# A selective-scan tower: the scanned states weighed by C on channel partitions and summed by TensorE

## The edit

The three tiles of a group are now 64 channels of both states each. C is stored to device memory as rows and each row is loaded back spread over 64 partitions (`c_wide`). After the scan GpSimd multiplies two tiles of a group by `c_wide`, VectorE the third, whose scan stays in PSUM. TensorE then multiplies each 128 by 128 block of the weighed states, as weights, with `fold` (two stacked identities of 64 columns) and adds up all 24 tiles of a sequence in PSUM (`add_up`), together with three further terms that are added as matmuls with the identity (`add_term`). ScalarE writes the first state's half of each `w` from group 3 on, GpSimd the second state's half, and ScalarE copies the sum out. `turn`, `accumulate`, `products`, `add_products` and `merge` are gone. The core of the diff:

```diff
+    TG = D // DH
     TILES = GROUPS * TG
-    VR, WR, AR, ER = 3, 4, 6, 6
-
-    BY_ACT = (3, 5, 8, 10, 12, 13)
-    PRODUCTS_AT = (12, 18, 27, 33, 39, 42)
-    JOIN = GROUPS - 1
+    VR, WR, AR, ER, CR = 3, 4, 8, 9, 4
+    LAG = 5
+
     LO, HI = 0.0001, 10.0
...
-        w = sb("w", [P, WR, JB, TG, P])
+        w = sb("w", [P, WR, JB, TG, 2, DH])
...
-        prod = sb("prod", [P, 2, JB, D])
+        c_wide = sb("c_wide", [P, CR, S])
+        c_rows = nc.dram_tensor("c_rows", [BATCH, N, S], f32, kind="Internal").ap()
...
+        def v_bank(tile):
+
+            group, r = divmod(tile, TG)
+            return pre[1][:, 1, :] if r == TG - 1 and group % 2 else v_ps[:, r, :]
+
+        def y_of(j):
+
...
-            for half in range(2):
-                js = slice(half * JB // 2, (half + 1) * JB // 2)
-                first = eng.tensor_tensor(w[:, slot, js, 0:2, :], s[b][:, js, 0:P].unsqueeze(2).broadcast_to([P, JB // 2, 2, P]),
-                                          of_states[:, js].broadcast_to([P, JB // 2, 2, P]), ALU.mult)
-            if group == 0:
...
-            return eng.tensor_tensor(w[:, slot, :, 2, :].rearrange("p j (a d) -> p j a d", a=2),
-                                     s[b][:, :, P:D].unsqueeze(2).broadcast_to([P, JB, 2, DH]),
-                                     of_states.broadcast_to([P, JB, 2, DH]), ALU.mult)
...
+            return eng.tensor_tensor(w[:, group % WR, :, q], s[b][:, :, q * DH:(q + 1) * DH].unsqueeze(2).broadcast_to(shape),
...
+        def write_w_state(eng, group, a):
+
+            b, g = divmod(group, GROUPS)
+            return eng.tensor_tensor(w[:, group % WR, :, :, a], s[b][:, :, :].rearrange("p j (q d) -> p j q d", q=TG),
+                                     bc[b][:, :, 2 * g + a:2 * g + a + 1].unsqueeze(3).broadcast_to([P, JB, TG, DH]), ALU.mult)
...
+        FRONT_AT = {("act", -6): (("sum_squares", 1),),
+                    ("act", -5): (("start_acc", 0),),
...
-                    ("pe", 4): (("turn_lnd", 1),),
-                    ("pe", 7): (("add_neighbours_last", 0),),
-                    ("pe", 10): (("add_neighbours_last", 1),)}
+                    ("pe", 6): (("turn_lnd_last", 0), ("turn_lnd_last", 1)),
+                    ("pe", 9): (("turn_lnd_last", 2),),
+                    ("pe", 10): (("add_neighbours_last", 0),),
+                    ("pe", 13): (("add_neighbours_last", 1),),
+                    ("pe", 8): (("add_start", 0),),
+                    ("pe", 12): (("add_h0", 0),),
+                    ("pe", 16): (("add_skip", 0),),
+                    ("pe", 32): (("add_start", 1),),
+                    ("pe", 35): (("add_h0", 1),),
+                    ("pe", 37): (("add_skip", 1),)}
...
+            def store_c(b):
+                sp.wait_ge(dtbc_done, b + 1)
+                sp.dma_start(c_rows[b], bcdtT[b][N:2 * N, :]).then_inc(c_stored[b], 16)
+                sp.wait_ge(c_stored[b], 16)
+
+            def widen_c(group):
+                b, g = divmod(group, GROUPS)
+                slot = group % CR
+                if group >= CR:
+                    sp.wait_ge(weighed_by_pool, (TG - 1) * (group - CR + 1))
+                    sp.wait_ge(weighed_by_dve, group - CR + 1)
+                for a in range(2):
+                    load(c_wide[a * DH:(a + 1) * DH, slot, :], c_rows[b, 2 * g + a:2 * g + a + 1, :].broadcast_to([DH, S]), c_in[slot])
+
+            store_c(0)
+            for group in range(CR):
+                widen_c(group)
+            store_c(1)
+            for group in range(CR, BATCH * GROUPS):
+                widen_c(group)
+
             for b in range(BATCH):
                 for half in range(2):
...
                 after(pool, v_ready, TG * (group - WR + 1))
-                write_w(nc.gpsimd, group).then_inc(w_ready, 1)
+                if group in W_ALL_BY_POOL:
+                    write_w_state(nc.gpsimd, group, 0)
+                write_w_state(nc.gpsimd, group, 1).then_inc(w_ready, 1)
...
+            def weigh_states(group):
+
+                c_loaded(pool, group)
+                for r in range(TG - 1):
+                    tile = TG * group + r
+                    pool.wait_ge(scanned, tile + 1)
+                    pool.tensor_tensor(e[:, tile % ER, :], e[:, tile % ER, :], c_wide[:, group % CR, :],
+                                       ALU.mult).then_inc(weighed_by_pool, 1)
...
-            def products(group):
...
+            def build_w(group):
                 b, g = divmod(group, GROUPS)
-                after(act, prod_added, products_before(group))
-                for half in range(2):
-                    act.wait_ge(eT_ready, 2 * group + half + 1)
-                    for j in (2 * half, 2 * half + 1):
-                        for nn in range(2):
-                            n = N + 2 * g + nn
-                            last = nc.scalar.mul(prod[:, nn, j, :], e_ps[:, j, nn * D:(nn + 1) * D], bc[b][:, j, n:n + 1])
-                    last.then_inc(prod_ready, 1)
+                if g == 0:
+                    act.wait_ge(s_done, b + 1)
+                after(act, v_ready, TG * (group - WR + 1))
+                for j in range(JB):
+                    last = nc.scalar.mul(w[:, group % WR, j, :, 0], s[b][:, j, :].rearrange("p (q d) -> p q d", q=TG),
+                                         bc[b][:, j, 2 * g:2 * g + 1])
+                last.then_inc(w_by_act, 1)
+
+            def copy_y(b, half):
+                nc.scalar.copy(acc[b][:, 2 * half:2 * half + 2, :].rearrange("p j d -> p (j d)"),
+                               e_ps[:, half, 0:2 * D]).then_inc(y_copied, 1)
...
-                after(dve, eT_ready, 2 * (tile // TG - ER // TG + 1))
-                nc.vector.tensor_tensor_scan(e[:, tile % ER, :], v_ps[:, tile % VR, :], abar[:, tile % AR, :], 0.0,
-                                             ALU.add, ALU.mult).then_inc(scan_done, 1)
-
-            def accumulate(group, half):
-
-                b, g = divmod(group, GROUPS)
...
-                        so_far = skip[b] if joins and nn == 0 else acc[b]
-                        nc.vector.scalar_tensor_tensor(acc[b][:, j, :], e_ps[:, j, nn * D:(nn + 1) * D],
-                                                       bc[b][:, j, n:n + 1], so_far[:, j, :], ALU.mult,
-                                                       ALU.add).then_inc(acc_step, 1)
+                if r < TG - 1:
+                    after(dve, summed, tile - ER + 1)
+                nc.vector.tensor_tensor_scan(e[:, tile % ER, :] if r < TG - 1 else v_bank(tile), v_bank(tile),
+                                             abar[:, tile % AR, :], 0.0, ALU.add, ALU.mult).then_inc(scanned, 1)
+
+            def weigh_states(group):
+
+                tile = TG * group + TG - 1
+                c_loaded(dve, group)
+                after(dve, summed, tile - ER + 1)
+                dve.wait_ge(scanned, tile + 1)
+                nc.vector.tensor_tensor(e[:, tile % ER, :], v_bank(tile), c_wide[:, group % CR, :],
+                                        ALU.mult).then_inc(weighed_by_dve, 1)
...
+                dve.wait_ge(summed, BATCH * TILES)
                 for j in of_half(half):
-                    last = nc.vector.bn_stats(stat3[:, j, :], acc[LAST][:, j, :])
+                    last = nc.vector.bn_stats(stat3[:, j, :], y_of(j))
...
             def weigh(tile):
...
+                group, r = divmod(tile, TG)
+                if group == 0:
+                    pe.wait_ge(first_w_ready, r + 1)
+                elif r == 0:
+                    pe.wait_ge(w_ready, group)
+                    if group not in W_ALL_BY_POOL:
+                        pe.wait_ge(w_by_act, by_act(group))
+                if tile == 2 * TG - 1:
+                    pe.wait_ge(soft_done, 2 * BATCH)
+                if r < TG - 1:
+                    after(pe, scanned, tile - TG + 1)
+                else:
+                    after(pe, weighed_by_dve, group - 1)
+                for j in range(JB):
+                    cols = P + 1 if j < JB - 1 else P
+                    last = nc.tensor.matmul(v_bank(tile)[:, j * P:j * P + cols], w[:, group % WR, j, r].rearrange("p a d -> p (a d)"),
+                                            bidiag[:, 0:cols], start=(j == 0), stop=(j == JB - 1), skip_group_check=True)
+                last.then_inc(v_ready, 1)
...
+            def add_up(tile):
+
                 b, k = divmod(tile, TILES)
                 group, r = divmod(tile, TG)
...
+                    pe.wait_ge(k_fold, 1)
...
+                if r < TG - 1:
+                    pe.wait_ge(weighed_by_pool, (TG - 1) * group + r + 1)
+                else:
+                    pe.wait_ge(weighed_by_dve, group + 1)
+                for j in range(JB):
+                    last = nc.tensor.matmul(y_of(j)[:, r * DH:(r + 1) * DH], e[:, tile % ER, j * P:(j + 1) * P], fold[:, :],
+                                            start=(k == 0 and j % 2 == 0), stop=(k == TILES - 1 and j % 2 == 1),
```

(149 more changed lines are left out.)

223 lines of the change are left out of this document (95 added, 128 removed).

## What the kernel has to compute

```python
bc = x @ W_bc
B_sel, C_sel = (bc[..., :n], bc[..., n:])
delta = jax.nn.softplus(x @ W_dt @ W_dtp + b_dt)
...
half = 0.5 * dE * A
denom = 1.0 - half
A_bar = (1.0 + half) / denom
B_bar = jnp.sqrt(dE) * B_sel[:, :, None, :] / denom
x_prev = jnp.concatenate([jnp.zeros_like(x[:, :1]), x[:, :-1]], axis=1)
x_in = 0.5 * (x + x_prev)
Bx = B_bar * x_in[..., None]
...
_, all_h = lax.associative_scan(op, (A_bar, Bx), axis=1)
y = jnp.sum(C_sel[:, :, None, :] * all_h, axis=-1)
return y + D_param * x
...
h = h + _L0_attn_ref(_layernorm(h, axis=-1), ...)
h = h + _L0_ffn_ref(_layernorm(h, axis=-1), ...)
```

## The kernel as it stood

| what | value |
| --- | --- |
| time, median of 3 runs | 177.56 us (175.53 to 177.61) |
| profiled execution, its own time | 175.85 us |
| span of its slowest core (core 3) | 174.0 us |
| spans of the 8 cores | 170.4 to 174.0 us |
| TensorE (PE) busy, share of the span | 147.1 us, 85% |
| VectorE (DVE) busy | 142.4 us, 82% |
| ScalarE (ACT) busy | 109.7 us, 63% |
| GpSimd (POOL) busy | 104.6 us, 60% |
| chain that ended last, by engine | PE 35%, ACT 24%, DVE 22%, POOL 10%, issue 6% |

### Its profile

The page is one execution under the profiler, slowest core; times in us unless marked ns, Lnnn a source line. Parts: engine busy times, 40 slices in busy tenths (PEclk is TensorE's granted clock), DMA queues, the critical chain, the costliest instruction groups (busy, mean ns, idle before and its releaser), DMA issues.

```text
span 174.0 us, 2928 instructions; the slowest of 8 cores (170.4 to 174.0 us)
## 1 busy us (share of the span) xinstructions
PE 147.1 (85%) x1013; PEld 116.1 (67%) x1013; DVE 142.4 (82%) x329; ACT 109.7 (63%) x222; POOL 104.6 (60%) x107
## 2 busy tenths in 40 slices
PE   7779495899799777999999987788998968698991
PEld 3448283457559676987988976676686857584371
DVE  6535849996985889799999999889789987995693
ACT  2101630259779899975979436897999986054950
POOL 6881005102006899999599994799999939542000
PEclk9999999789999978999999999999999999999659
DMA  2434840000000000000000000000000000100102
GB/s 61 87 44 111 224 124 0 0 0 0 2 4 0 0 0 4 4 0 0 0 4 0 0 0 4 0 0 2 6 0 0 0 0 4 45 0 0 49 0 90
DMA packets 5538, 3.78 MB, mean 22 GB/s; under 512 B 2402, under 2 KB 4948, under 8 KB 5524
## 3 DMA queue, kind: packets, MB, share of 16 engines
q1 hardware_dynamic: 4980, 3.56, 7.6%
q0 software_dynamic: 256, 0.03, 0.8%
q10 hardware_dynamic: 288, 0.01, 0.1%
HBM read 2.81 MB, written 0.79 MB: 21 GB/s over the span
## 4 chain that ended last, share of the span: by engine, by line
PE 35%; ACT 24%; DVE 22%; POOL 10%; issue 6%; DVEq 0%; ACTq 0%; POOLq 0%
DVE e L1136 8%; PE banks L1405 6%; ACT prod L767 4%; PE banks L1429 4%; DVE acc L1156 4%; ACT abar L757 4%; POOL skip L544 4%; PE banks L1257 4%; POOL w L353 3%; PE banks L1450 3%; PE banks L1451 3%; PE banks L1276 2%; PE banks L1252 2%; PE banks L1480 2%; POOL w L357 2%
## 5 line engine op out<-in xcount | busy, mean ns | idle before, releaser
L1136 DVE TENSOR_TENSOR_SCAN e<-banks,abar 128x512 f32<-128x512 f32 x48 | 55.6, 1204 | 2.6 <-ACT abar L757 2.6
L1405 PE MATMUL banks<-bidiag,w 128*128 128x129 f32 (+1 forms) x384 | 49.7, 280 | 6.3 <-DVE e L1136 6.2
L1405 PEld LDWEIGHTS banks<-bidiag,w 128*128 128x128 f32 x384 | 46.0, 193 | 8.9 <-DVE e L1136 5.5
L353 POOL TENSOR_TENSOR w<-s,bc 128x512 f32<-128x512 f32 x30 | 30.7, 1043 | 10.8 <-ACT bc L667 10.7
L1429 PE MATMUL banks<-ident,e 128*128 128x128 f32 x192 | 26.7, 286 | 4.8 <-DVE e L1136 2.8
L757 ACT ACTIVATE abar<-xT_lo,abias_lo 128x512 f32<-128x512 f32 x32 | 22.6, 730 | 11.6 <-DVE e L1136 11.5
L1156 DVE SCALAR_TENSOR_TENSOR acc<-banks,bc,acc 128x192 f32<-128x192 f32 x72 | 25.0, 407 | 3.7 <-PE banks L1429 3.7
L1429 PEld LDWEIGHTS banks<-ident,e 128*128 128x128 f32 x192 | 21.8, 146 | 8.4 <-DVE acc L1156 3.7
L544 POOL TENSOR_TENSOR skip<-skip,prod 128x768 f32<-128x768 f32 x12 | 21.8, 1817 | 5.0 <-ACT prod L767 4.5
L483 POOL TENSOR_SCALAR rstd<-mv 128x4 f32<-128x4 f32 x4 | 0.8, 194 | 27.3 <-DVE mv L903 16.4
L357 POOL TENSOR_TENSOR w<-s,bc 128x512 f32<-128x512 f32 x15 | 16.8, 1120 | 0.0
(11 more groups left out here) (223 smaller groups left out, 246.3 us busy)
## 6 DMA issues: line engine op xcount, KB each, us to landing
out_h<-xn SPq DMA_DIRECT2D x4, 192.0 KB, 2.0
w2raw<-in_ffn_w2T SPq DMA_DIRECT2D x1, 576.0 KB, 6.8
vid_b<-in_var_ids SPq DMA_DIRECT2D x2, 256.0 KB, 3.6
wraw_lo<-in_ffn_w1T SPq DMA_DIRECT2D x1, 384.0 KB, 4.3
aa_row<-in_alpha_a SPq DMA_DIRECT2D x1, 384.0 KB, 6.0
wraw_hi<-in_ffn_w1T SPq DMA_DIRECT2D x1, 192.0 KB, 5.0
feat<-in_tok_table,tok_sb POOLq DMA_INDIRECT x8
aw_row<-in_alpha_w SPq DMA_DIRECT2D x1, 96.0 KB
```

The source lines that it names most:

```text
L353: first = eng.tensor_tensor(w[:, slot, js, 0:2, :], s[b][:, js, 0:P].unsqueeze(2).broadcast_to([P, JB // 2, 2, P]), of_states[:, js].broad ...
L1136: nc.vector.tensor_tensor_scan(e[:, tile % ER, :], v_ps[:, tile % VR, :], abar[:, tile % AR, :], 0.0, ALU.add, ALU.mult).then_inc(scan_don ...
L1405: last = nc.tensor.matmul(v_ps[:, tile % VR, j * P:j * P + cols], w[:, group % WR, j, r, :], bidiag[:, 0:cols], start=(j == 0), stop=(j == ...
```

## Measured

New time over old: 1.128, so slower.

| | before | after |
| --- | --- | --- |
| time, median of 10 runs each | 177.78 us (175.53 to 178.47) | 200.65 us (198.13 to 203.91) |
| ratio after to before | | 1.128, 95% interval 1.120 to 1.136 |
| profiled execution, time and span | 175.85 and 174.0 us | 200.02 and 198.2 us |
| first scan starts, mean of 8 cores | 55.9 us | 58.2 us |
| first to last scan, mean of 8 cores | 90.8 us | 109.2 us |

The kernel is 12.8% slower, against a forecast of 195 us in a range of 184 to 204. Of the 23.7 us that the mean span grew, 18.4 lie between the first and the last scan, 2.3 ahead and 2.9 behind. In some executions the cores of one die are granted a lower clock and the time is some per cent longer; the column "undisturbed" further down is the median without these, 200.2 us for the kernel after.

What follows compares the result with a forecast made beforehand. TensorE was to bound the scan loop: 74.9 + 20 + 9.6 = 104.5 us where 86 were available, 18.5 more, plus some 3 for waits, perhaps 2 less behind the loop; 195 us predicted from 177.56, range 184 to 204.

Steps and rivals of the forecast that it cites:

- VectorE would stop being the limit: Scan loop: 64 multiply-adds of 22.1 us go, 16 products of about 0.65 us come; VectorE falls from 79.0 to some 67 us.
- Narrow f32 matmuls would cost as much as wide ones: Summing matmuls on TensorE: weight loads pace them, 64 columns save nothing; 360 records of 125 ns, 45 us, 20 more.
- The rival: Summing matmuls follow their columns; TensorE near 83 us, under the 86, kernel near 171 us; faster by over 2%: 0.10.
- The terms: Three terms of each sequence, moved to TensorE: 24 records of 384 columns at 0.40 us, 9.6 us more.
- 18.5 us at the least: Scan loop stretch: TensorE's work becomes 104.5 us where 86 were available, so the stretch grows by at least this.
- one short sum, perhaps 2 us less: Behind the loop: the last turn and its accumulation become a product and one short sum, perhaps 2 us less.
- stay under that: Scan loop: C's loads, GpSimd and ScalarE (70.8 us busy) stay under TensorE's 104.5 us.
- 3 us for all waits: Scan loop: some 3 us more for waits that remain at the change of sequence.

## Afterwards

### Why the prediction was right, and where it missed

**What happened.** The kernel went from 177.78 to 200.65 us because the change gave TensorE, which had little room, 27 us more to do in the scan loop (80.2 to 107.0 us busy from the first scan to the last sum, mean of the cores, overlaps counted once), and the loop's length became TensorE's work: 90.8 us from the first to the last scan before, 109.2 after, with TensorE busy 9.3 us or more of every ten from 90 to 180 us on the slowest core, at full granted clock. The main part is the sum over states as f32 matmuls. A variant that differs only in keeping the weighed states in bf16 for that sum took 179.25 us, which gives back nearly all of the slowdown; the busy time of the summing matmuls fell from 48.3 to 13.4 us.

**VectorE would stop being the limit.** It gave up 64 multiply-adds of 22.1 us in the stretch and took on 16 products, put at 0.65 us each by a nearby row. They measured 665 ns, and VectorE's busy time fell from 142.4 to 131.9 us. Right, and worth nothing, as TensorE led.

**Narrow f32 matmuls would cost as much as wide ones.** The prediction read this from a 68-column matmul at 125 ns a record whose weight loads were busy all the time, and put the 384 records of a 64-column sum at that. They were busy 126 ns. The rival, that they follow their columns and the kernel ends near 171 us, is refuted from both sides: with 128 columns in place of 64 the kernel took 200.01 us and a record 132 ns, and in bf16, with the same 64 columns, a record took 70 ns. (The rival's sum left less room than its 83 us says: half of a 129-column record, 41.7 us for 288 before, is 72 ns, which makes 85.6 us.) What paces them is the f32 weights: a load is busy 124 ns a record (47.7 us for 384), against 60 ns in bf16 (7.7 us for 128). "TensorE: Matmul & The Clock Gate" of the Trainium skill, under "Weight-path perf modes", says that the faster path for weight loads is taken by itself for 128 weights of a type other than f32; the two load times agree. Its section on LDWEIGHTS gives a load by its columns, about 107 ns for 128 as an estimate; the 112 ns from record to record in a stretch without gaps is near that, and for the bf16 load the measured 60 ns decides.

**The terms.** Three terms a sequence, formerly added on GpSimd and VectorE, were put at 9.6 us on TensorE. They were busy 8.7. What they cost in time is less: leaving them out of the changed kernel gave 2.0 to 3.3 us, and 5.2 to 6.0 once the hole described below was closed.

**Missed: how much TensorE's work in the scans would grow.** The forecast added 29.6 us of busy time to TensorE's 74.9 in a stretch of 86, for "18.5 us at the least" more there. With the hole described below closed, the time from the first to the last scan was 103.4 us, 12.6 more and not 18.5. Two terms were too large. First, the sums of 15 groups were put into the stretch, but TensorE sums a tile five tiles after it weighs one, so 40 records come behind the last scan and not 24: 2.0 us. Second, the forecast added busy times of single groups to a time in which overlapping groups are counted once. Group by group TensorE's busy time from the first to the last scan grew from 95.4 to 122.9 us, 27.5; counted once it grew from 78.7 to 98.5, 19.8 (core 3 before, core 0 of the variant). Where summing and weighing groups alternate without a gap, they take 1.79 us a pair and not 1.00 and 1.11.

**Missed: the tail.** The forecast called what comes behind the loop "one short sum, perhaps 2 us less"; the tail, from the last scan's start to the end, takes 28.3 us in place of 25.4. The timeline of core 6 after:

```profile
170.84 0.69 DVE L1194 TENSOR_TENSOR e<-banks,c_wide 128x512 f32<-128x512 f32 x1
171.56 4.60 PE L1479 MATMUL banks<-fold,e 128*128 128x64 f32 x40
...
176.21 0.63 DVE L1236 BATCH_NORM_STATS2 stat<-banks 128x6 f32<-128x192 f32 x2 [4.67 <-PE banks L1479]
```

The last scan starts at 169.49 us and the statistics 6.7 us later, behind 40 records of 4.60 us. Before, a turn in two halves overlapped the accumulation of each, and the statistics of the first half began 3.8 us after the last scan's start (148.1 to 151.88 us). That these 4.60 us are what lengthens the tail is read from the timelines; no run moved them.

**Missed: ScalarE and GpSimd "stay under that".** As totals over the loop they did (76.7 and 68.6 us of 114.2 on core 6). But ScalarE writes its half of `w` in order behind the logarithms and table loads of the second sequence, and once in the loop TensorE stood 4.3 us for it on every core, and VectorE 6.9 on core 6, with a granted clock of 0.70 to 0.94 in the stretch from 80 to 90 us. The forecast had 3 us for all waits. Giving that half to GpSimd for two groups brought the kernel to 194.95 us, 5.7 less, about a quarter of the slowdown, and the clock in that stretch to 1.00. Busy shares could not show it; the order of ScalarE's instructions in the diff could.

**The total.** The terms of the forecast add up to 18.5 + 3 - 2 = 19.5 us more, of which it took 17.4 for its 195 us; the mean span grew by 23.7. Without the hole the scans grew by 5.9 us less than forecast and the tail by 4.9 more; the hole was worth 5.8 us of the scans where 3 were allowed, and the first scan came 2.3 us later (58.2 against 55.9 us), which was not forecast at all. The direction and its cause were right. That the number came so near owes something to luck, as the scans' error of 5.9 us and the tail's of 4.9 nearly cancel.

### What to carry to other kernels

Before moving a reduction onto TensorE, count its f32 matmuls as records with their weight loads: here a matmul with a 128 by 128 f32 block as weights was busy 252 ns at 64 columns and 264 at 128 (its two records took 224 where groups followed each other without a gap), an f32 transpose of the block 139 ns, a matmul with a bf16 block 70 ns. Do not add a group's busy time to an engine's busy total: the total counts overlaps once, and here that made the forecast 7.7 us too large. If the data must be the weights, fewer columns bring nothing, a smaller type does, where the result can bear the rounding. And when half of a buffer's writing moves to an engine with a burst of other work, look at what stands in front of it in that engine's order, not at its busy share.

### What the runs showed of the hardware

The lower clock is not a fixed price of a gap. In the changed kernel without its three terms TensorE stood 1.99 us at the same place on all eight cores, ten tiles into the second sequence. On core 7 it was then granted 0.72 and 0.59 in two stretches of ten microseconds; on cores 0 and 4 it kept 1.00, and on the other five it was granted 0.66 to 0.83 in the first stretch. The loops of cores 0 and 7 differ by 4.1 us. Work taken off TensorE can thus return less than its time: with the sum in bf16 TensorE's busy time in the loop fell by 30.6 us and the loop by 21.1, with a mean clock of 0.91 to 0.93 where it had been 0.96 to 0.97. The missing 9.5 us are gaps; that the fall would be larger than 30.6 us at the full clock is argued from the longer records and was not run.

A multiply of VectorE with both operands in SBUF, ahead of the loop, went from 0.96 us to 2.40 when the change moved GpSimd's skip product beside it (before, it ran at 60.9 us). Core 5 of the kernel after:

```profile
41.27 2.40 DVE L1078 TENSOR_TENSOR lnd<-soft,rms_row 128x768 f32<-128x768 f32 x1
```

```profile
41.01 1.85 POOL L545 TENSOR_TENSOR skip<-xn,d_row 128x768 f32<-128x768 f32 x1
```

"SBUF — State Buffer" of the Trainium skill, under "Who interferes with whom", states that a VectorE instruction with two inputs in SBUF contends with a GpSimd one that reads SBUF, and that the ports they share are locked exclusively: VectorE's ends 0.81 us after GpSimd's, nearly its own length, which agrees. On core 1 VectorE's multiply came first and kept its 0.96 us, and then the others paid, GpSimd's product with 2.42 us and VectorE's next four instructions with 2.74 in place of 1.24:

```profile
41.88 0.96 DVE L1078 TENSOR_TENSOR lnd<-soft,rms_row 128x768 f32<-128x768 f32 x1
42.09 2.42 POOL L545 TENSOR_TENSOR skip<-xn,d_row 128x768 f32<-128x768 f32 x1
...
42.76 2.74 DVE L1035 TENSOR_SCALAR xn<-h,mv,rstd 128x192 f32<-128x192 f32 x4
```

Either way it costs 1.4 to 1.5 us: from the start of that multiply to the first scan it was 14.0 us on every core before, and is 15.4 to 15.5 on six cores after. That is most of the 2.3 us by which the first scan came later. The rest comes from core 6 (19.9 us) and core 3 (16.7), which were granted 0.65 and 0.97 between 50 and 60 us, and 0.84 and 0.86 in the ten microseconds before.
